# Beta as 64 rows of batch and head, and the logarithm of softplus as one polynomial

## The chip, the cores and the metric

One Trainium2 chip, one of its cores. The metric is the device time of one execution in microseconds (us). TensorE does the matrix products, VectorE (DVE in the profile) and ScalarE (ACT) the elementwise work, GpSimd (POOL) some of it, and SyncE (SP) issues the transfers.

## The reference, cut to what matters

One layer: a gated delta-rule attention with 16 heads over 4 sequences of 1024 tokens of width 512, then a mixture of experts. Only the gates matter here:

```python
g = (h @ Wf1 @ Wf2).reshape(B, T, H, NG)
g_eff = -exp(A_log)[:, None] * softplus(g + dt_bias.reshape(H, NG))
beta = sigmoid(h @ Wb)
```

`h` is the layer-normed input. Both gates are used by the recurrence that follows, one step per token: the state is multiplied by `exp(g_eff)`, and `beta` scales the correction.

## The kernel before

There are three blocks, one after the other, with a barrier between them. The **gates' stage** (the first block in `attention`, lines 155 to 449) normalises the input and makes both gates for every token. The **main loop** (from line 621) walks over 128 units of one head and one piece of tokens. The **mixture** follows.

The gates' stage goes over 8 chunks, j = 0 to 7, of 128 tokens of all 4 sequences (512 columns). Each chunk passes through the engines in this order:

- VectorE, `layer_norm(j)` (line 301): statistics per sequence (305), their combination (311), then, once ScalarE's `inverse_std(j)` (lines 369 and 371) has given the inverse deviation, the four normalising `tensor_scalar` (315).
- TensorE (426 to 449): sixteen transposes of the chunk (436); once ScalarE has copied the results into `xT` (376), four matmuls with `wb` of 128x16 (441) for the 16 beta logits, four with `wf1` (445), and after ScalarE's copy `f1_sb` (382) one with `wf2` (449). Each float32 matmul is two passes in the profile, each with a weight load of its own (x8 for four matmuls).
- ScalarE, `chunk(j)` (373): the `xT` copies, `b_exp` = exp(-logit) (380), `f1_sb`, then `decays(j-1)` (396), and z, z_abs = |z| and z_exp = exp(-|z|) (386, 388, 390). After it come `inverse_std(j+1)` and `turn_decays(j-1)` (403, 409).
- VectorE, `gates(j)` (319): beta = 1/(1 + b_exp), on 16 partitions of 512 columns (323, 326), then log(1 + z_exp) as a series in s = z_exp/(2 + z_exp): an addition (336), a division (337), two products (338, 339) and eight more steps (340 to 343), and the sum with max(z, 0) (344). Each step waits for the one before.
- GpSimd makes products of neighbouring decays in seven steps (292), and ScalarE copies them into `decay_turned`.

VectorE's order is `layer_norm(j+1)`, then `gates(j)`. SyncE, in `store(j)` (232), stores beta after the division, then `decay_turned` after ScalarE's copy (237), and between two stores it loads a chunk of input for two rounds later (244). Both stores count on one semaphore, and the division of chunk j waits for it, since it overwrites `b_out`:

```python
dve.wait_ge(scratch_stored, j * 32 + 32)
nc.vector.reciprocal(b_out[:], b_den[:]).then_inc(beta_steps, 1)
```

Thus it waits for the store of the decays of chunk j-1 too. The block ends when SyncE has seen all stores (249).

In the main loop SyncE loads, for each unit, beta of its head broadcast to 128 partitions into `beta_u` (626) and the decays (629); `beta_u` is read at lines 1084 and 1085. The order of the work of all engines in that loop is written out by hand and isn't touched.

Of the kernel before, what the change touches and what calls it, by code (L numbers as in the profile page):

```python
# [20 lines left out]
P = 128  # L21
# [40 lines left out]
def preln_delta_moe(nc, x, Wq, Wk, Wv, conv_q, conv_k, conv_v, Wf1, Wf2, Wb, A_log, dt_bias, Wg, bg,  # L62
                    norm_w, Wo, gate_W, W1, b1, W2, b2, out):
    B, T, D = x.shape
    H = A_log.shape[0]
    HC = Wq.shape[1]
    NG = Wf2.shape[1] // H
    GG = P // NG
    KC = D // P
    J = T // P  # L70
    UC = B * P
    TAPS = conv_q.shape[1]
    HALO = TAPS - 1
    LEVELS = 7
    SCALE = float(P) ** -0.5
    L2_EPS, LN_EPS = 1e-6, 1e-5
    E, _, FF = W1.shape
    FCH = [(0, 128), (128, 128), (256, FF - 256)]
    NF = len(FCH)
    assert HC == H * P and UC == 512 and H * NG == P and H % 2 == 0 and J % 2 == 0 and J > 2 and 256 < FF <= 384  # L80


    GRAIN = 2.0 ** 46
    assert 1 << LEVELS == P

    PRODUCTS = [(2 * UC - (2 * UC >> l), UC >> l) for l in range(LEVELS + 1)]
    PC = PRODUCTS[-1][0] + PRODUCTS[-1][1]

    y_scratch = nc.dram_tensor("y_scratch", [J, B, P, H, P], F32, kind="Internal").ap()
    beta_scratch = nc.dram_tensor("beta_scratch", [H, J, UC], F32, kind="Internal").ap()  # L90
    decay_scratch = nc.dram_tensor("decay_scratch", [H, NG, J, PC], F32, kind="Internal").ap()

    with ExitStack() as whole:
        bank = [whole.enter_context(nc.psum_tensor(f"bank{i}", [P, 512], F32)) for i in range(8)]
        ident = whole.enter_context(nc.sbuf_tensor("ident", [P, P], F32))
        ones = whole.enter_context(nc.sbuf_tensor("ones", [P, P], F32))
        ln_eps = whole.enter_context(nc.sbuf_tensor("ln_eps", [P, 1], F32))
        with ExitStack() as ctx:
            attention(nc, ctx, locals())
        with ExitStack() as ctx:  # L100
            mixture(nc, ctx, locals())


def attention(nc, ctx, env):
# [50 lines left out]
    with ExitStack() as c0:  # L155
# [6 lines left out]
        wf1 = sb0("wf1", [P, KC, P])  # L162
        wf2 = sb0("wf2", [P, P])
        wb = sb0("wb", [P, KC, H])
        dt_col = sb0("dt_col", [P, 1])
        alog_col = sb0("alog_col", [P, 1])
        rate_col = sb0("rate_col", [P, 1])
# [3 lines left out]
        log_var = sb0("log_var", [P, B])  # L171
        rstd = sb0("rstd", [P, B])
        f1_sb = sb0("f1_sb", [P, UC])
        b_exp = sb0("b_exp", [H, UC])
        b_den = sb0("b_den", [H, UC])
        b_out = sb0("b_out", [H, UC])
        z = sb0("z", [P, UC])
        z_abs = sb0("z_abs", [P, UC])
        z_exp = sb0("z_exp", [P, UC])
        z_s = sb0("z_s", [P, UC])  # L180
        z_s2 = sb0("z_s2", [P, UC])
        z_sum = sb0("z_sum", [P, UC])
        softplus = sb0("softplus", [P, UC])
        decay = sb0("decay", [P, PC])
# [20 lines left out]
        waits_passed0 = sem0("waits_passed0")  # L205
        decay_ready = sem0("decay_ready")
        products_ready = sem0("products_ready")
        scratch_stored = sem0("scratch_stored")
        decay_copied = sem0("decay_copied")
        turned_ready = sem0("turned_ready")  # L210
        NCONST = 5 + NG
        ATANH = [2.0 / n for n in range(1, 16, 2)]
        SP_STEPS = 4 + len(ATANH)

        block = c0.enter_context(nc.Block())

        @block.sync
        def _(sp):
            x_chunks = x.rearrange("b (j t) d -> j t b d", t=P)
            for p in range(2):  # L220
                sp.dma_start(xt[p][:], x_chunks[p]).then_inc(x_loaded[p], 16)
            sp.dma_start(wf1[:], Wf1.rearrange("(k p) f -> p k f", p=P)).then_inc(consts_loaded, 16)
            sp.dma_start(wf2[:], Wf2).then_inc(consts_loaded, 16)
            sp.dma_start(wb[:], Wb.rearrange("(k p) h -> p k h", p=P)).then_inc(consts_loaded, 16)
            sp.dma_start(dt_col[:], dt_bias.rearrange("(c o) -> c o", o=1)).then_inc(consts_loaded, 16)
            sp.dma_start(norm_w_col[:], norm_w.rearrange("(c o) -> c o", o=1)).then_inc(consts_loaded, 16)
            for g in range(NG):
                sp.dma_start(alog_col[g::NG, :], A_log.rearrange("(c o) -> c o", o=1)).then_inc(consts_loaded, 16)
            sp.sem_inc(scratch_stored, 32)
            load_head(sp, 0, 0)  # L230

            def store(j):
                sp.wait_ge(beta_steps, j * 2 + 2)
                sp.dma_start(beta_scratch[:, bass.ds(j, 1), :].rearrange("h a c -> h (a c)"),
                             b_out[:]).then_inc(scratch_stored, 16)
                sp.wait_ge(turned_ready, j + 1)
                sp.dma_start(decay_scratch.rearrange("h g j c -> (h g) j c")[:, bass.ds(j, 1), :]
                             .rearrange("h a c -> h (a c)"), decay_turned[:]).then_inc(scratch_stored, 16)

            with sp.Fori(0, J // 2 - 1) as jj:  # L240
                for p in range(2):
                    j = sp.snap(jj * 2 + p)
                    sp.wait_ge(x_transposed, j * KC + KC)
                    sp.dma_start(xt[p][:], x_chunks[bass.ds(j + 2, 1)].rearrange("a t b d -> (a t) b d")) \
                        .then_inc(x_loaded[p], 16)
                    store(j)
            for j in range(J - 2, J):
                store(j)
            sp.wait_ge(scratch_stored, 32 * (J + 1))

        @block.gpsimd
        def _(pool):
            nc.gpsimd.memset(ident[:], 0.0).then_inc(pool_steps, 1)
            pool.wait_ge(pool_steps, 1)
            nc.gpsimd.affine_select(out=ident[:], in_=ident[:], compare_op=ALU.not_equal, fill=1.0, base=0,
# [40 lines left out]
        def _(dve):  # L296
# [22 lines left out]
            def gates(j):  # L319
# [2 lines left out]
                dve.wait_ge(beta_exp_ready, j + 1)  # L322
                nc.vector.tensor_scalar(b_den[:], b_exp[:], 1.0, None, ALU.add).then_inc(beta_steps, 1)
                dve.wait_ge(beta_steps, j * 2 + 1)
                dve.wait_ge(scratch_stored, j * 32 + 32)
                nc.vector.reciprocal(b_out[:], b_den[:]).then_inc(beta_steps, 1)


# [4 lines left out]
                    dve.wait_ge(sp_vec_steps, n + k)  # L333

                dve.wait_ge(z_exp_ready, j + 1)
                chained(1, nc.vector.tensor_scalar(z_s[:], z_exp[:], 2.0, None, ALU.add))
                chained(2, nc.vector.reciprocal(z_s[:], z_s[:]))
                chained(3, nc.vector.tensor_tensor(z_s[:], z_s[:], z_exp[:], ALU.mult))
                chained(4, nc.vector.tensor_tensor(z_s2[:], z_s[:], z_s[:], ALU.mult))
                chained(5, nc.vector.tensor_scalar(z_sum[:], z_s2[:], ATANH[-1], None, ALU.mult))  # L340
                for k, c in enumerate(ATANH[-2:0:-1]):
                    chained(6 + k, nc.vector.scalar_tensor_tensor(z_sum[:], z_sum[:], c, z_s2[:], ALU.add, ALU.mult))
                chained(SP_STEPS, nc.vector.scalar_tensor_tensor(z_sum[:], z_sum[:], ATANH[0], z_s[:], ALU.add, ALU.mult))
                nc.vector.scalar_tensor_tensor(softplus[:], z[:], 0.0, z_sum[:], ALU.max,
                                               ALU.add).then_inc(softplus_ready, 1)

# [12 lines left out]
        def _(act):  # L359
            nc.scalar.preload_act_table_set("natural_log_exp_and_others")  # L360
            act.wait_ge(consts_loaded, 16 * NCONST)
            nc.scalar.activation(alog_col[:], alog_col[:], ACT.Exp).then_inc(rate_steps, 1)
            act.wait_ge(rate_steps, 2)
            act.wait_ge(pool_steps, 3)
# [8 lines left out]
            def chunk(j, first):  # L373
# [3 lines left out]
                act.wait_ge(beta_logits_done, j + 1)  # L377
                if not first:
                    act.wait_ge(beta_steps, j * 2 - 1)
                nc.scalar.activation(b_exp[:], bank[5][0:H, :], ACT.Exp, scale=-1.0).then_inc(beta_exp_ready, 1)  # L380
                act.wait_ge(f1_done, j + 1)
                nc.scalar.activation(f1_sb[:], bank[4][:], ACT.Copy).then_inc(f1_ready, 1)
                if not first:
# [14 lines left out]
            def turn_decays(j):  # L398


                act.wait_ge(products_ready, j * LEVELS + LEVELS)
                act.wait_ge(scratch_stored, j * 32 + 32)
                nc.scalar.activation(decay_turned[:], decay[:], ACT.Copy).then_inc(decay_copied, 1)
                act.wait_ge(decay_copied, j + 1)
                for l in range(1, LEVELS):
# [21 lines left out]
        def _(pe):  # L427
            pe.wait_ge(pool_steps, 2)
            pe.wait_ge(consts_loaded, 16 * NCONST)
            with pe.Fori(0, J // 2) as jj:  # L430
                for p in range(2):
                    j = pe.snap(jj * 2 + p)
# [5 lines left out]
                        last.then_inc(x_transposed, 1)  # L438
                    pe.wait_ge(xT_ready, j * KC + KC)
                    for k in range(KC):  # L440
                        last = nc.tensor.matmul(bank[5][0:H, :], wb[:, k, :], xT[:, k, bass.ds(j * UC, UC)],
                                                start=k == 0, stop=k == KC - 1)
                    last.then_inc(beta_logits_done, 1)
                    for k in range(KC):
                        last = nc.tensor.matmul(bank[4][:], wf1[:, k, :], xT[:, k, bass.ds(j * UC, UC)],
# [177 lines left out]
    @block.sync  # L623
    def _(sp):
        def load_unit(h, j, odd):
            sp.dma_start(beta_u[:], beta_scratch[bass.ds(h, 1), bass.ds(j, 1), :].rearrange("a b c -> (a b) c")
                         .to_broadcast([P, UC])).then_inc(unit_loaded.sem, 16)
            rows = decay_scratch[bass.ds(h, 1), :, bass.ds(j, 1), :].rearrange("a g b c -> (a g) (b c)")
            sp.dma_start(decay_u[odd][:], rows.unsqueeze(1).to_broadcast([NG, GG, PC])).then_inc(unit_loaded.sem, 16)

# [1141 lines left out]
```

## Time and profile before

| | us |
|---|---|
| median of 3 runs | 5943.55 (5943.12 to 5943.6) |
| the profiled execution | 5939.43 |
| its span, first to last instruction | 5937.7 |

In the profile, busy time of an engine leaves out its waits and the issuing of transfers; the column "idle before" of a group is the time its engine stood still just ahead of it, and the name behind the arrow is what ended that time. In a timeline the first column is the start and the second the duration. PE is TensorE's matmuls and PEld its weight loads, which lie beside them; the granted clock is a share of full speed.

### The profile page before, as it was taken

The page shows a single profiled execution, that of the slowest core. Times are in us where ns is not written, and L with a number is a line of the kernel's source. Part 1 is how long each engine was busy: PE and PEld are TensorE (multiplying, and loading weights), DVE is VectorE, ACT ScalarE, POOL GpSimd, SP SyncE. Part 2 cuts the span into 40 slices and gives each one's busy share as a digit, 9 for nine tenths or more (in the row PEclk, how much of TensorE's full clock was granted, in tenths as well). Part 3 has the DMA queues.
Part 4 walks back from the last instruction along what each step waited for, and adds up shares of the span by engine and source line. Part 5 has one row for each costly group of instructions (what it writes and reads, how often), then busy time and mean ns, then how long its engine had stood idle before and what let it go on. Part 6 is the DMA issues. An engine that isn't in the chain of part 4 may idle for free. (4 is left out here: it accounts for less than half of the span.)

```text
span 5937.7 us, 89715 instructions
## 1 busy us (share of the span) xinstructions
PE 5559.8 (94%) x30136; PEld 3929.1 (66%) x30136; DVE 4414.1 (74%) x9483; ACT 3017.6 (51%) x5573; POOL 1672.6 (28%) x1766
## 2 busy tenths in 40 slices
PE   4699999999999999999999999999999999899999
PEld 2377777777777777777777777777777777544444
DVE  7688888888888888888888888888888888311110
ACT  3355555555555555565555555555565555201110
POOL 2233333333333333333333333333333333000000
PEclk8799999999999999999999999999999999999999
DMA  2111110101111111101011111111111101231221
GB/s 74 45 28 36 29 37 27 35 26 36 29 36 29 36 29 29 36 29 35 27 33 29 36 29 36 29 36 29 36 29 35 27 27 29 89 108 52 82 76 48
DMA packets 183711, 235.84 MB, mean 40 GB/s; under 512 B 25048, under 2 KB 128088, under 8 KB 179168
## 3 DMA queue, kind: packets, MB, share of 16 engines
q1 hardware_dynamic: 111072, 188.22, 10.6%
q10 hardware_dynamic: 72192, 41.95, 2.3%
q8 instruction: 245, 4.01, 0.3%
q14 instruction: 202, 1.65, 0.1%
HBM read 183.75 MB, written 46.38 MB: 39 GB/s over the span
## 5 line engine op out<-in xcount | busy, mean ns | idle before, releaser
L685 PE MATMUL bank<-xT,weights 128*128 128x512 f32 x4096 | 2128.4, 607 | 35.6 <-PEq L155 35.6
L1339 POOL TENSOR_TENSOR KR<-KR,decay_u 128x256 f32<-128x256 f32 x768 | 662.9, 863 | 1752.4 <-PE bank L712 1745.8
L712 PEld LDWEIGHTS bank<-KQ,KR 128*128 128x128 f32 x7168 | 908.0, 191 | 189.1 <-issue 181.8
L965 DVE TENSOR_TENSOR KQ<-KQ,decay_u 128x512 f32<-128x512 f32 x896 | 733.2, 818 | 357.7 <-PE bank L712 357.5
L950 DVE SCALAR_TENSOR_TENSOR conv<-pre,taps,conv 128x512 f32<-128x512 f32 x1152 | 963.1, 844 | 17.9 <-ACT conv L1167 8.8
L712 PE MATMUL bank<-KQ,KR 128*128 128x128 f32 x7168 | 962.3, 277 | 4.5 <-DVE KQ L965 3.1
L987 DVE COPY_PREDICATED all_pairs<-level_mask,bank 128x256 f32<-128x256 int32 x1792 | 823.0, 525 | 0.0
L685 PEld LDWEIGHTS bank<-xT,weights 128*128 128x128 f32 x4096 | 663.8, 192 | 190.0 <-issue 167.2
L1213 ACT ACTIVATE T_inv<-bank 128x256 fp32r<-128x256 f32 x640 | 250.0, 391 | 793.0 <-PE bank L754 788.7
L754 PE MATMUL bank<-ZI,X 128*128 128x64 f32 x2560 | 431.7, 294 | 204.8 <-DVE ZI L1015 204.6
L736 PE MATMUL bank<-T_inv,pairs 128*128 128x128 f32 x1536 | 569.5, 455 | 2.6 <-ACT T_inv L1213 1.8
L754 PEld LDWEIGHTS bank<-ZI,X 128*128 128x128 f32 x2560 | 345.7, 191 | 316.0 <-DVE ZI L1015 295.7
L736 PEld LDWEIGHTS bank<-T_inv,pairs 128*128 128x128 f32 x1536 | 291.0, 190 | 368.6 <-issue 269.9
L1333 POOL TENSOR_TENSOR KR<-KR,decay_u 128x128 f32<-128x128 f32 x128 | 118.0, 922 | 1240.5 <-PE bank L712 1240.5
L1526 PE MATMUL bank<-wo,y_in 128*128 128x512 f32 x1024 | 446.4, 595 | 13.9 <-DMA wo<-in_L_attn_Wo 13.9
L1151 ACT ACTIVATE pre<-bank 128x512 f32<-128x512 f32 x384 | 227.1, 591 | 377.5 <-DVE y_rn L1064 291.2
L1177 ACT ACTIVATE silu<-conv 128x512 f32<-128x512 f32 x256 | 161.4, 630 | 456.1 <-DVE conv L950 456.1
L1351 POOL TENSOR_TENSOR squares_rest<-conv,squares 128x512 fp32r<-128x512 f32 x256 | 364.2, 1423 | 71.1 <-POOL conv L1347 71.1
L998 DVE SCALAR_TENSOR_TENSOR pairs<-bank,level_mask 128x128 fp32r<-128x128 f32 x1536 | 372.3, 282 | 0.0
L1526 PEld LDWEIGHTS bank<-wo,y_in 128*128 128x128 f32 x1024 | 193.1, 191 | 248.3 <-issue 248.1
L1015 DVE TENSOR_TENSOR ZI<-bank,ident_each 128x256 fp32r<-128x256 f32 x768 | 320.0, 417 | 32.3 <-PE bank L736 32.3
L759 PE MATMUL bank<-X,ZI 128*128 128x128 f32 x1536 | 329.6, 297 | 4.4 <-DVE ZI L1015 4.4
(168 smaller groups left out, 9089.9 us busy)
## 6 DMA issues: line engine op xcount, KB each, us to landing
decay_u<-decay_scratch SPq DMA_DIRECT2D x128, 510.0 KB
beta_u<-beta_scratch SPq DMA_DIRECT2D x128, 256.0 KB
y_scratch<-y_rn ACTq DMA_DIRECT2D x128, 256.0 KB, 2.3
y_in<-y_scratch SPq DMA_DIRECT2D x32, 1024.0 KB, 4.8
xt<-in_L_attn_hidden_states SPq DMA_DIRECT2D x8, 1024.0 KB, 5.1
x_in<-in_L_attn_hidden_states SPq DMA_DIRECT2D x32, 256.0 KB, 5.1
out<-o_out ACTq DMA_DIRECT2D x32, 256.0 KB, 2.0
w<-in_L_ffn_W SPq DMA_DIRECT2D x8, 704.0 KB, 5.0
```

Source lines behind the costliest of these rows:

```text
L685: last = nc.tensor.matmul(bank[w % 2][:], weights[par][:, w, k, :], xT[:, k, u % J * UC:(u % J + 1) * UC], start=k == 0, stop=k == KC - 1)
L712: last = nc.tensor.matmul(to[:, :, i], KR[:, cols(i)], second if i < COUPLES else second[:, :, ::-1, ::-1], start=True, stop=True)
L736: last = nc.tensor.matmul(to, pairs[:, l - 1, cols(r)], first_sides(T_inv, l, r), start=True, stop=True)
L754: last = nc.tensor.matmul(bank[5][:, half_cols(i)], X[b % 2][:, cols(i)], halves(ZI[:, cols(i % COUPLES)], l, i // COUPLES), start=True, s ...
L759: last = nc.tensor.matmul(to, ZI[:, cols(r)], second_sides(X[b % 2], l, r), start=True, stop=True)
L950: nc.vector.scalar_tensor_tensor(conv[:, w], pre[:, w, :, t:t + P], taps[par][:, w, t:t + 1], conv[:, w], ALU.mult, ALU.add).then_inc(step ...
L965: nc.vector.tensor_tensor(second_halves, second_halves, pair[:, :, 0:1].unsqueeze(1).to_broadcast([P, 2, blocks, 1 << l]), ALU.mult).then_ ...
L987: nc.vector.copy_predicated(halves(all_pairs[:, :, at], l, 1 - turned), mask[:, turned].bitcast(I32).unsqueeze(1) .to_broadcast([P, 2, UC ...
L998: last = nc.vector.scalar_tensor_tensor(halves(to, l, 1 - turned), src[:, 0, turned], 1.0 / GRAIN, mask[:, turned], ALU.mult, ALU.mult)
L1339: nc.gpsimd.tensor_tensor(firsts, firsts, second.to_broadcast([P, 2, UC >> (l + 2), 1 << l]), ALU.mult).then_inc(keys_scaled.sem, 1)
L1351: nc.gpsimd.tensor_tensor(squares_rest[:, w], conv[:, w].rearrange("p b t -> p (b t)"), squares[:, w], ALU.subtract).then_inc(squares_rest ...
L1526: last = nc.tensor.matmul(bank[j % 2][:], y_in[j % 2][:, h, :], wo[:, h, :], start=h == 0, stop=h == H - 1)
```

## The change

- The beta weights are copied four times into a cleared tensor `wb_each`: for sequence b, columns b*16 to b*16+15 hold `wb` and the other 48 are zero. For each chunk sixteen matmuls of 128 columns (4 parts of the width, 4 sequences) add up in one bank of 64 rows (sequence and head) by 128 columns, in place of four of 512 columns into 16 rows. Clearing is GpSimd's first instruction, the copies are ScalarE's first four.
- `b_exp`, `b_den` and `b_out` are 64x128, and beta lies in memory as [chunk, sequence, head, token]. The main loop reads it for each unit as four pieces of 128 tokens.
- The stores of beta count on a semaphore of their own, and the division waits for that one alone.
- log(1 + z_exp) is a polynomial of degree 11 in z_exp: one product and ten steps of multiply and add, without a division.

```diff
-    beta_scratch = nc.dram_tensor("beta_scratch", [H, J, UC], F32, kind="Internal").ap()
+    beta_scratch = nc.dram_tensor("beta_scratch", [J, B, H, P], F32, kind="Internal").ap()
...
+        wb_each = sb0("wb_each", [P, KC, B, B * H])
...
-        b_exp = sb0("b_exp", [H, UC])
-        b_den = sb0("b_den", [H, UC])
-        b_out = sb0("b_out", [H, UC])
+        b_exp = sb0("b_exp", [B * H, P])
+        b_den = sb0("b_den", [B * H, P])
+        b_out = sb0("b_out", [B * H, P])
...
-        ATANH = [2.0 / n for n in range(1, 16, 2)]
-        SP_STEPS = 4 + len(ATANH)
+        LOG1P = [1.0, -0.4999997913837433, 0.33332496881484985, -0.24986496567726135,
+                 0.19885820150375366, -0.16087622940540314, 0.12377995997667313, -0.08188040554523468,
+                 0.04100657254457474, -0.013187825679779053, 0.001986696384847164]
+        SP_STEPS = len(LOG1P)
...
-            sp.sem_inc(scratch_stored, 32)
+            sp.sem_inc(beta_stored, 16)
+            sp.sem_inc(scratch_stored, 16)
...
-                sp.dma_start(beta_scratch[:, bass.ds(j, 1), :].rearrange("h a c -> h (a c)"),
-                             b_out[:]).then_inc(scratch_stored, 16)
+                sp.dma_start(beta_scratch[bass.ds(j, 1)].rearrange("a b h t -> (a b h) t"), b_out[:]).then_inc(beta_stored, 16)
...
+            nc.gpsimd.memset(wb_each[:], 0.0).then_inc(wb_cleared, 1)
             nc.gpsimd.memset(ident[:], 0.0).then_inc(pool_steps, 1)
...
-                dve.wait_ge(scratch_stored, j * 32 + 32)
+                dve.wait_ge(beta_stored, j * 16 + 16)
                 nc.vector.reciprocal(b_out[:], b_den[:]).then_inc(beta_steps, 1)
...
-                chained(1, nc.vector.tensor_scalar(z_s[:], z_exp[:], 2.0, None, ALU.add))
-                chained(2, nc.vector.reciprocal(z_s[:], z_s[:]))
-                chained(3, nc.vector.tensor_tensor(z_s[:], z_s[:], z_exp[:], ALU.mult))
-                chained(4, nc.vector.tensor_tensor(z_s2[:], z_s[:], z_s[:], ALU.mult))
-                chained(5, nc.vector.tensor_scalar(z_sum[:], z_s2[:], ATANH[-1], None, ALU.mult))
-                for k, c in enumerate(ATANH[-2:0:-1]):
-                    chained(6 + k, nc.vector.scalar_tensor_tensor(z_sum[:], z_sum[:], c, z_s2[:], ALU.add, ALU.mult))
-                chained(SP_STEPS, nc.vector.scalar_tensor_tensor(z_sum[:], z_sum[:], ATANH[0], z_s[:], ALU.add, ALU.mult))
+                chained(1, nc.vector.tensor_scalar(z_sum[:], z_exp[:], LOG1P[-1], None, ALU.mult))
+                for k, c in enumerate(LOG1P[-2::-1]):
+                    chained(2 + k, nc.vector.scalar_tensor_tensor(z_sum[:], z_sum[:], c, z_exp[:], ALU.add, ALU.mult))
...
             act.wait_ge(consts_loaded, 16 * NCONST)
+            act.wait_ge(wb_cleared, 1)
+            for b in range(B):
+                last = nc.scalar.activation(wb_each[:, :, b, b * H:(b + 1) * H], wb[:], ACT.Copy)
+            last.then_inc(wb_ready, 1)
             nc.scalar.activation(alog_col[:], alog_col[:], ACT.Exp).then_inc(rate_steps, 1)
...
-                nc.scalar.activation(b_exp[:], bank[5][0:H, :], ACT.Exp, scale=-1.0).then_inc(beta_exp_ready, 1)
+                nc.scalar.activation(b_exp[:], bank[5][0:B * H, 0:P], ACT.Exp, scale=-1.0).then_inc(beta_exp_ready, 1)
...
-                act.wait_ge(scratch_stored, j * 32 + 32)
+                act.wait_ge(scratch_stored, j * 16 + 16)
...
                     for k in range(KC):
-                        last = nc.tensor.matmul(bank[5][0:H, :], wb[:, k, :], xT[:, k, bass.ds(j * UC, UC)],
-                                                start=k == 0, stop=k == KC - 1)
+                        for b in range(B):
+                            last = nc.tensor.matmul(bank[5][0:B * H, 0:P], wb_each[:, k, b, :],
+                                                    xT[:, k, bass.ds(j * UC + b * P, P)],
+                                                    start=k == 0 and b == 0, stop=k == KC - 1 and b == B - 1)
...
-            sp.dma_start(beta_u[:], beta_scratch[bass.ds(h, 1), bass.ds(j, 1), :].rearrange("a b c -> (a b) c")
-                         .to_broadcast([P, UC])).then_inc(unit_loaded.sem, 16)
+            sp.dma_start(by_batch(beta_u[:]), beta_scratch[j, :, h, :].unsqueeze(0).to_broadcast([P, B, P])) \
+                .then_inc(unit_loaded.sem, 16)
```

## Rows read from the trace of the kernel before

**Rows 1.** Busy time of each engine in the gates' stage and the main loop.

```profile
core 0: us, PE busy (x) PEld busy (x) DVE busy (x) ACT busy (x) POOL busy (x), PEclk, DMA share, GB/s
0.00:222.70 222.70, 99.80 (x272) 45.94 (x272) 155.32 (x217) 69.01 (x154) 39.78 (x102) 0.77 0.19 64
222.70:5080.00 4857.30, 4636.63 (x27744) 3507.05 (x27745) 4121.39 (x9014) 2852.94 (x5224) 1632.80 (x1664) 1.00 0.11 32
```

**Rows 2.** Waits in the gates' stage: us in total, times, longest.

```profile
DVE b_out L326 <- DMA decay_scratch<-decay_turned: 23.7, 7, 7.8
```

**Rows 3.** Timeline of one chunk in the middle: start, us, instruction.

```profile
78.97 1.92 DVE L315 TENSOR_SCALAR xt<-xt,mv,rstd 128x512 f32<-128x512 f32 x4 [0.60 <-ACT rstd L371]
...
80.81 0.41 DVE L323 TENSOR_SCALAR b_den<-b_exp 16x512 f32<-16x512 f32 x1
...
81.86 0.41 SPq L244 DMA_DIRECT2D xt<-in_L_attn_hidden_states  x1
...
83.79 3.34 DVE L326 RECIPROCAL b_out<-b_den 16x512 f32<-16x512 f32 x1 [2.58 <-DMA decay_scratch<-decay_turned]
...
85.48 3.60 PE L441 MATMUL bank<-xT,wb 128*16 x8 [0.86 <-ACT xT L376]
...
87.06 0.35 DVE L336 TENSOR_SCALAR z_s<-z_exp 128x512 f32<-128x512 f32 x1
...
92.75 4.33 DVE L342 SCALAR_TENSOR_TENSOR z_sum<-z_sum,z_s 128x512 f32<-128x512 f32 x6
...
98.44 2.46 DVE L305 BATCH_NORM_STATS2 stats<-xt 128x6 f32<-128x512 f32 x4
...
102.15 1.92 DVE L315 TENSOR_SCALAR xt<-xt,mv,rstd 128x512 f32<-128x512 f32 x4 [0.60 <-ACT rstd L371]
```

**Rows 4.** Timeline of the first chunk.

```profile
16.24 2.52 DVE L315 TENSOR_SCALAR xt<-xt,mv,rstd 128x512 f32<-128x512 f32 x4 [0.69 <-ACT rstd L371]
...
23.27 3.60 PE L441 MATMUL bank<-xT,wb 128*16 x8 [0.78 <-ACT xT L376]
...
30.54 0.60 ACT L382 ACTIVATE f_sb<-bank 128x512 f32<-128x512 f32 x1 [3.05 <-PE bank L445]
...
33.73 0.63 ACT L390 ACTIVATE z_exp<-z_abs 128x512 f32<-128x512 f32 x1
...
34.82 1.92 DVE L315 TENSOR_SCALAR xt<-xt,mv,rstd 128x512 f32<-128x512 f32 x4 [13.05 <-ACT rstd L371]
```

**Rows 5.** Groups of transfers by line: count, KB each, us to landing.

```profile
xt<-in_L_attn_hidden_states SPq DMA_DIRECT2D x8, 1024.0 KB, 5.1
```

**Rows 6.** Timeline of TensorE's weight loads in a unit of the main loop.

```profile
1055.73 0.97 PEld L793 LDWEIGHTS bank<-state,KQ_scan 128*128 128x128 f32 x8
1056.62 0.97 PEld L712 LDWEIGHTS bank<-KQ,KR 128*128 128x128 f32 x8
```

**Rows 7.** Costliest groups, by shape: count, busy us, mean ns, idle before.

```profile
L712 PE MATMUL bank<-KQ,KR 128*128 128x128 f32 x7168 | 962.3, 277 | 4.5 <-DVE KQ L965 3.1 <-issue 1.3
L441 PEld LDWEIGHTS bank<-xT,wb 128*16 128x16 f32 x64 | 6.1, 105 | 29.1 <-issue 29.1
L409 ACT ACTIVATE decay_turned<-decay 128x64 f32<-128x64 f32 x8 | 2.1, 263 | 0.3
```

**Rows 8.** Timeline at the start of the stage, ScalarE.

```profile
12.26 0.20 ACT L362 ACTIVATE alog_col<-alog_col 128x1 f32<-128x1 f32 x1 [10.17 <-DMA alog_col<-in_L_attn_A_log]
```

**Rows 9.** Timeline of the end of the stage.

```profile
213.60 0.69 DVE L344 SCALAR_TENSOR_TENSOR softplus<-z,z_sum 128x512 f32<-128x512 f32 x1
...
222.75 13.14 PE L685 MATMUL bank<-xT,weights 128*128 128x512 f32 x24 [35.63 <-PEq L155]
```

**Rows 10.** Timeline of the beta matmuls of chunks 5 and 6.

```profile
132.00 5.49 PE L441 MATMUL bank<-xT,wb 128*16 x8 [0.86 <-ACT xT L376]
...
155.23 5.82 PE L441 MATMUL bank<-xT,wb 128*16 x8 [0.87 <-ACT xT L376]
```

**Rows 11.** Busy time and granted clock while chunk 6's beta matmuls ran.

```profile
155.20:161.00 5.80, 5.77 (x9) 1.00 (x9) 5.73 (x4) 0.00 (x0) 0.00 (x0) 0.61 0.23 79
```

**Rows 12.** Timeline of one unit: beta's load and its use.

```profile
1031.20 0.33 SPq L626 DMA_DIRECT2D beta_u<-beta_scratch  x1
...
1067.16 0.42 DVE L1084 TENSOR_TENSOR KR<-silu,beta_u 128x256 f32<-128x256 f32 x1
```

More of the change, by code:

```diff
@@ L179, in attention @@
         z_exp = sb0("z_exp", [P, UC])
-        z_s = sb0("z_s", [P, UC])
-        z_s2 = sb0("z_s2", [P, UC])
         z_sum = sb0("z_sum", [P, UC])
@@ L207, in attention @@
         products_ready = sem0("products_ready")
+        beta_stored = sem0("beta_stored")
         scratch_stored = sem0("scratch_stored")
+        wb_cleared = sem0("wb_cleared")
+        wb_ready = sem0("wb_ready")
         decay_copied = sem0("decay_copied")
@@ L248, in _ @@
                 store(j)
-            sp.wait_ge(scratch_stored, 32 * (J + 1))
+            sp.wait_ge(beta_stored, 16 * (J + 1))
+            sp.wait_ge(scratch_stored, 16 * (J + 1))
         @block.gpsimd
         def _(pool):
+            nc.gpsimd.memset(wb_each[:], 0.0).then_inc(wb_cleared, 1)
             nc.gpsimd.memset(ident[:], 0.0).then_inc(pool_steps, 1)
@@ L429, in _ @@
             pe.wait_ge(consts_loaded, 16 * NCONST)
+            pe.wait_ge(wb_ready, 1)
             with pe.Fori(0, J // 2) as jj:
```

## The prediction

> **What bounds the kernel now.** I first cut the span at the barriers [rows 1]. The change has its work in the first 222.7 us, 3.7% of the span. There TensorE is busy for 99.8 us and VectorE for 155.3, so the stage is no matter of TensorE's throughput; the main loop, where TensorE is busy for 4637 of 4857 us, runs the same arithmetic after the change and touches it only through the load of beta.
>
> Next come the waits of the stage [rows 2]: the division that writes beta stood still for 23.7 us in 7 rounds, each time until the store of the previous chunk's decays had landed. Then the timeline of a chunk in the middle [rows 3]: one normalisation starts at 78.97 and the next at 102.15, so a chunk takes **23.18 us**. VectorE fills that from end to end, apart from the 2.58 us ahead of the division and 0.60 ahead of the normalisation. VectorE, with that wait, sets the pace of a chunk.
>
> What would set it otherwise is seen in the first chunk [rows 4], where VectorE has no gates to make: from the start of one normalisation (16.24) to the next (34.82) the chunk goes through transposes, beta matmuls, the two products of the decay, z and z_exp, and back to the inverse deviation: 18.58 us. In the middle the part ahead of the beta matmuls is shorter, 85.48 - 78.97 = 6.51 [rows 3]; the rest, 34.82 - 23.27 = 11.55 [rows 4]. So this second ring, through TensorE and ScalarE, takes **18.06 us** and lies 5.1 us under VectorE's. It is what comes next once VectorE gets faster.
>
> **The change, part by part.** *Beta on VectorE.* From b_den to the step after the division 87.06 - 80.81 = 6.25 us go by [rows 3]. The division takes 3.34 us for 512 columns on 16 partitions; for 128 columns on 64 I take a quarter, 0.84, and for the addition, the two starts and the own wait 0.4: 1.25 us. The wait on the decays' store goes; the one left, for the previous beta store, is for a transfer issued about a chunk earlier. This saves 5.0 us (bounds 4.5 to 5.4).
>
> *The logarithm.* From the first step to the next statistics 98.44 - 87.06 = 11.38 us [rows 3]. Afterwards one tensor_scalar, 0.39 with its gap as the first step has, then ten steps and the final sum at 4.33/6 = 0.72: 0.39 + 11 x 0.72 = 8.31. This saves 3.07 us.
>
> VectorE then needs, per chunk, 1.84 for the normalisation, 1.25, 8.31, and 3.71 from the statistics to the next normalisation [rows 3]: 15.1 us. That is below 18.06, so VectorE leaves the path; of the 8.1 us saved on it at most 5.1 count, and the exact costs of both edits matter only in the last chunk.
>
> *What lies on the second ring.* The decay of ScalarE (line 396) comes between f1_sb and z. The softplus that it wants is done 1.84 + 1.25 + 8.31 = 11.4 us after a normalisation starts; f1_sb starts at 6.51 + (30.54 - 23.27) = 13.8 [rows 3, 4], so it is ready 2.4 us early. SyncE's queue: the input load waits behind the decays' store and is issued 81.86 - 78.97 = 2.9 us after the normalisation [rows 3]; with 5.1 to landing [rows 5] the chunk is there at 8.0, and the statistics want it at 11.4. Both stay hidden, with 2.4 and 3.4 us to spare; if that cover goes, the rest shows once per chunk.
>
> *Sixteen matmuls for four.* This is on the ring. Eight passes of 512 columns took 3.60 us [rows 3]. Now there are 32 passes of 128 columns, each behind a weight load of 64 columns. The trace has no such shape; the nearest is the main loop, where bursts of 8 passes of 128 columns with full 128-column loads follow each other: two neighbouring bursts start 0.89 us apart [rows 6], 0.111 a pass, with 277 ns for a single pass [rows 7]. So 31 x 0.111 + 0.277 = 3.72, **0.12 us more** per chunk. That is the lower end. The upper end: if load and product don't overlap. A 16-column load takes 0.105 [rows 7], a 128-column one 0.97 - 7 x 0.111 = 0.19 [rows 6]; with 0.14 for 64 columns, a pass is 0.25 and the stage 8.0, 4.4 us more. I take the lower, as its row has the same pass width and a larger load.
>
> *At the start.* ScalarE's four copies come ahead of the exponential of A_log at 12.26 [rows 8], for whose result VectorE waits before its first statistics, so they shift everything. A copy of 128x64 takes 263 ns by itself [rows 7]: at most 1.05, at least half of that where they overlap; I take 0.70. GpSimd's clearing is hidden: its constants are wanted much later.
>
> *The main loop.* Beta's load is split into pieces of 512 bytes. It is issued at 1031.20, and its first reader starts at 1067.16 [rows 12]: 36 us of cover. I cost it at nothing.
>
> **The sum,** in starts of the normalisation: chunk 0 at 16.24 + 0.70 = 16.94; chunk 1 after 18.58 + 0.12, at 35.64; six rounds of 18.06 + 0.12 = 18.18 bring chunk 7 to 144.72. Its z_exp starts 6.51 + (33.73 - 23.27) + 0.12 = 17.09 later, at 161.81, and ends at 162.44. Here VectorE is on the path again: 0.39 + 10 x 0.72 = 7.59 to the start of the last softplus, at 170.03. From there to the first matmul of the main loop it took 222.75 - 213.60 = 9.15 us [rows 9], and nothing in that changes. The main loop starts at 179.2 rather than 222.75: **43.6 us earlier**.
>
> One correction. In chunks 5 and 6 the beta matmuls took 5.49 and 5.82 us rather than 3.60 [rows 10], with a granted clock of 0.61 over the second [rows 11], so partly at 1.2 GHz rather than 2.4, after a pause of TensorE. Under VectorE's ring that was free; now it would be paid. I leave two such chunks in, 1.89 + 2.22 = 4.1 us, and get 39.5. Against the profiled execution, 5939.4, this gives 5899.9; the median of the runs lies 4.1 above that execution, so the forecast is 5904 us.
>
> **The rivals.**
>
> *Weight loads in the open.* Four times as many loads, each paid in full: 8 chunks x 4.4 = 35 us come back, and 43.6 + 1 - 35 - 4.1 leaves a gain of 5: 5938, no change. With the full 128-column load a chunk would even pass 23.18. For it: each short pass has a new load. Against it: the 0.111 us between passes of the same width [rows 6]. The Trainium skill has this rule on the page "TensorE: Matmul & The Clock Gate", part 3, The mechanism: a weight load overlaps with running matmuls only where their row groups differ. These loads use all rows, and by that rule this rival would be the forecast; the bursts of the main loop, also on all rows, speak against it.
>
> *The clock stays low.* If in all eight chunks TensorE enters the beta matmuls at 1.2 GHz, as in chunks 5 and 6, it costs 8 x 2.05 = 16.4 rather than 4.1: 5916. For it: the pauses between chunks stay. Against it: six of eight chunks were at full clock, and the pauses get shorter.
>
> *A late load of beta* makes it slower. The mechanism is line 626 in the main loop: four times as many pieces of a quarter of the size. It decides from the point where the landing takes over 36 us after issue; then each further microsecond is paid in 127 units, and 0.5 us over would give a loss of 64 against 39.5: 5968. For it: nothing but the smaller pieces. Against it: the 1 MB load needs 5.1 us [rows 5], this one is a quarter of that.
>
> That the wait only moves is the last way to fail: beta's store is behind the decays' store in SyncE's queue. But it is issued once beta is made, and the wait for it comes a full chunk later.
>
> **How the numbers follow.** The forecast has 0.74, the low clock 0.14, the loads in the open 0.08, the late load 0.04. The forecast's own range runs from no low-clock chunk (4 us less, 5900) and copies at half (5899) to another two chunks or a microsecond per chunk of waits among the three engines (5912). To leave out at most 0.2 in all, the range takes in the low clock too: 5897 to 5918. This kernel's measurement tells about 0.2%, 12 us, from no change. Faster by more holds for the forecast and the low clock: 0.88; within it the loads in the open: 0.08; slower the late load: 0.04.
>
> **What would show it.** In the profile after, the normalisations should start 18 to 18.5 us apart, with VectorE idle ahead of them until ScalarE's inverse deviation; no wait of the beta division on a transfer; 32 short passes in 3.7 us; the first matmul of the main loop near 180 to 184; and the time from there to the end unchanged. Beta passes 0.2 us or more apart, normalisations still 22 us or more apart, or a longer main loop would make the prediction wrong.

## The result, and the profile after

The changed kernel takes **5920.97 us** (median of 6 runs, 5914.45 to 5924.72), the kernel before 5942.03 beside it: a ratio of 0.9963 with a 95% interval of 0.995 to 0.9976. It is faster by 21 us, where 39.5 were forecast, and its time lies 3 us above the forecast's range. The profiled execution took 5922.23 us, with a span of 5920.5.

What was to happen on VectorE did. The timeline of VectorE in one chunk in the middle, after the change (start, duration, instruction, idle time just before it), against [rows 3]:

```profile
117.63 1.92 DVE L324 TENSOR_SCALAR xt<-xt,mv,rstd 128x512 f32<-128x512 f32 x4 [6.08 <-ACT rstd L379]
119.46 0.21 DVE L332 TENSOR_SCALAR b_den<-b_exp 64x128 f32<-64x128 f32 x1
119.80 0.94 DVE L335 RECIPROCAL b_out<-b_den 64x128 f32<-64x128 f32 x1
120.67 0.35 DVE L345 TENSOR_SCALAR z_sum<-z_exp 128x512 f32<-128x512 f32 x1
...
128.94 2.47 DVE L314 BATCH_NORM_STATS2 stats<-xt 128x6 f32<-128x512 f32 x4
...
138.12 1.92 DVE L324 TENSOR_SCALAR xt<-xt,mv,rstd 128x512 f32<-128x512 f32 x4 [6.08 <-ACT rstd L379]
```

From the addition to the step after the division it takes 120.67 - 119.46 = 1.21 us (forecast 1.25), with no wait on a transfer, and the logarithm takes 128.94 - 120.67 = 8.27 (forecast 8.31). VectorE now stands idle for 6.08 us ahead of each normalisation, until ScalarE's inverse deviation: it no longer sets the pace of a chunk. But two normalisations lie 138.12 - 117.63 = **20.49 us** apart, and 18.18 were forecast.

Where the difference sits is seen on TensorE. Its timeline for the first three chunks after the change (transposes, then beta):

```profile
19.56 3.68 PE L445 MATMUL bank<-ident,xt 128*128 128x128 f32 x16 [19.56 <-DVE xt L324]
...
24.02 3.70 PE L451 MATMUL bank<-xT,wb_each 128*64 x32 [0.78 <-ACT xT L384]
...
37.64 3.67 PE L445 MATMUL bank<-ident,xt 128*128 128x128 f32 x16 [4.48 <-DVE xt L324]
...
42.17 6.04 PE L451 MATMUL bank<-xT,wb_each 128*64 x32 [0.86 <-ACT xT L384]
...
58.14 3.68 PE L445 MATMUL bank<-ident,xt 128*128 128x128 f32 x16 [4.48 <-DVE xt L324]
...
62.69 6.03 PE L451 MATMUL bank<-xT,wb_each 128*64 x32 [0.87 <-ACT xT L384]
```

In chunk 0 the 32 passes take 3.70 us, as forecast (3.72). In each of the seven others they take 6.02 to 6.06. The stretches of the third chunk, transposes and then beta (the last three numbers of a line are the granted clock, the share of the DMA engines and GB/s):

```profile
58.10:62.60 4.50, 3.68 (x16) 3.28 (x16) 4.20 (x8) 2.39 (x4) 0.00 (x0) 0.50 0.79 248
62.60:68.60 6.00, 5.92 (x32) 5.79 (x32) 5.79 (x9) 0.00 (x0) 0.00 (x0) 0.59 0.22 82
```

TensorE pauses 4.48 us ahead of the transposes, does them at 0.50, that is at 1.2 GHz, and goes through most of its beta passes at that level too (0.59 over the whole stretch). By their durations it does so in every chunk from 1 to 7: the low clock that the forecast allowed for two.

The end of the stage, against [rows 9]:

```profile
186.32 0.69 DVE L348 SCALAR_TENSOR_TENSOR softplus<-z,z_sum 128x512 f32<-128x512 f32 x1
...
195.55 1.19 PE L696 MATMUL bank<-xT,weights 128*128 128x512 f32 x1 [19.03 <-PEq L155]
```

The main loop starts at 195.55 us, 27.2 earlier than before; 39.5 was forecast. The missing 12.3 are, worked out, the low clock in five more chunks than allowed for. A slow chunk's beta passes cost 6.04 - 3.70 = 2.34 us, and 7 x 2.34 - 4.1 = 12.3. The rest of the span, 5937.7 - 222.75 = 5714.95 us before, took 5920.5 - 195.55 = 5724.95: **10.0 us longer**, where the forecast had it unchanged. Of these, 7.5 lie between the last unit's first use of beta and the first matmul of the mixture, the drain of the main loop: 88.5 us after, 81.0 before. That stretch before the change (busy time of each engine, then the granted clock):

```profile
5049.00:5130.00 81.00, 58.96 (x350) 47.13 (x351) 40.41 (x90) 33.93 (x60) 8.80 (x9) 0.85 0.14 47
```

and after it:

```profile
5024.30:5112.80 88.50, 66.29 (x351) 52.05 (x351) 40.37 (x89) 34.23 (x60) 8.52 (x9) 0.77 0.13 44
```

The same instructions, with VectorE and ScalarE busy for the same time, and a lower granted clock: 0.77 against 0.85.

### The profile page after: what moved, and what is told of

Read it like the earlier page. It is cut to its first block and busy times, and to the rows that moved or that the text cites. A ratio compares the mean times of both kernels' runs of the same rounds, so it can differ in the third digit from the quotient of the medians.

```text
span 5920.5 us, 90189 instructions
## 1 busy us (share of the span) xinstructions
PE 5583.8 (94%) x30328; PEld 3974.2 (67%) x30328; DVE 4370.1 (74%) x9475; ACT 3016.3 (51%) x5577; POOL 1675.8 (28%) x1767
```

## The experiments

"Start" is the start of the main loop in the experiment's profile, and a ratio is to the kernel before, run beside it.

**E1, the changed kernel once more**, no edit.

> The changed kernel once more. Clock theory (TensorE enters the beta matmuls of chunks 1 to 7 at 1.2 GHz, after the pause ahead of the transposes, and the extra us on the main loop come from the clock in its drain): the same 6.0 us for the 32 passes in seven chunks, the main loop's start at 195 to 196 us again, but the time from there to the end anywhere from 5714 to 5725 us. Load theory (beta's load in four pieces slows the main loop): that time again 5725 us, 10 us over the kernel before. Median by both: 5915 to 5923 us.

The median is 5921.43, the ratio 0.9962 (0.9948 to 0.9975), the start 195.6. The beta passes of chunks 1 to 7 take 6.02 to 6.09 us, and the drain takes 88.7 us. The low clock in seven chunks is no chance of one execution. For the late 10 us this run does not tell the theories apart.

**E2, TensorE kept busy in the pause.**

```diff
                     nc.tensor.matmul(bank[6][:], wf2[:], f1_sb[:], start=True, stop=True).then_inc(f2_done, 1)
+                    for _ in range(5):
+                        nc.tensor.matmul(bank[7][:], wf2[:], f1_sb[:], start=True, stop=True)
```

> The changed kernel with five more 128x512 products with wf2 into an unused bank after each chunk's last product, so that TensorE does not pause before the next transposes. Clock theory: the 32 beta passes take 3.7 us in all eight chunks, normalisations start 17.3 to 18.3 us apart, the main loop starts at 174 to 181 us, median 5900 to 5908 us. Pass theory (a short pass behind a 64-column load costs 0.19 us whatever the clock): 6.0 us stay in seven chunks, start at 195 us or later, median 5921 us or more.

The median is **5890.87**, the ratio 0.9912 (0.9899 to 0.9926), the start 170.6. The timeline of TensorE in its third chunk:

```profile
56.50 1.96 PE L445 MATMUL bank<-ident,xt 128*128 128x128 f32 x16 [0.19 <-DVE xt L324]
59.50 3.70 PE L451 MATMUL bank<-xT,wb_each 128*64 x32 [1.03 <-ACT xT L384]
```

and the granted clock there:

```profile
56.50:59.40 2.90, 1.96 (x16) 1.73 (x16) 2.68 (x5) 2.06 (x4) 0.00 (x0) 1.00 0.65 201
59.40:63.10 3.70, 3.60 (x32) 3.47 (x32) 3.52 (x6) 0.00 (x0) 0.00 (x0) 1.00 0.77 276
```

With the pause down to 0.19 us and the clock at 1.00, the same 32 passes take 3.70 us, and the transposes 1.96 rather than 3.68. Normalisations are 16.62 us apart. The pass theory falls and the clock theory holds. Spacing, start and median lie below what it gave, as I had not counted that the transposes had been slow all along. Chunk 0, with no pause filled ahead of it, took 5.96 us for beta in this execution.

**E3, the change without its 64 rows.**

```diff
-                        for b in range(B):
-                            last = nc.tensor.matmul(bank[5][0:B * H, 0:P], wb_each[:, k, b, :],
-                                                    xT[:, k, bass.ds(j * UC + b * P, P)],
-                                                    start=k == 0 and b == 0, stop=k == KC - 1 and b == B - 1)
+                        last = nc.tensor.matmul(bank[5][0:H, :], wb[:, k, :], xT[:, k, bass.ds(j * UC, UC)],
+                                                start=k == 0, stop=k == KC - 1)
...
-        b_out = sb0("b_out", [B * H, P])
+        b_out = sb0("b_out", [H, UC])
...
-                sp.dma_start(beta_scratch[bass.ds(j, 1)].rearrange("a b h t -> (a b h) t"), b_out[:]).then_inc(beta_stored, 16)
+                sp.dma_start(beta_scratch[:, bass.ds(j, 1), :].rearrange("h a c -> h (a c)"), b_out[:]).then_inc(beta_stored, 16)
```

with the old layout and the old load, and without the clearing and the copies.

> The change without its 64 rows: beta on 16 rows of 512 columns with four matmuls, the old layout and load; own semaphore and polynomial stay. Clock theory: the eight long passes also enter at 1.2 GHz and take 5.4 to 6.1 us in most chunks, normalisations about 20.5 us apart, the main loop's start at 193 to 197 us, median 5917 to 5924 us: the 64 rows are worth nothing. Pass theory: 3.6 us in most chunks, normalisations 18.1 us apart, start near 178 us, median 5904 us.

The median is 5916.17, a little under what the clock theory gave, the ratio 0.9954 (0.994 to 0.9967), the start 196.9. The granted clock in its third chunk, transposes and then the eight long passes:

```profile
59.60:64.10 4.50, 3.68 (x16) 3.28 (x16) 4.33 (x4) 2.39 (x4) 0.00 (x0) 0.50 0.83 271
64.10:70.10 6.00, 5.92 (x9) 1.03 (x9) 5.73 (x9) 0.00 (x0) 0.00 (x0) 0.60 0.17 64
```

The long passes are slowed in the same way (5.76 to 6.06 us in all eight chunks), normalisations lie 20.35 to 20.48 us apart, and the stage is 1.3 us longer than in E1, since here chunk 0 was slow too (5.76 us for beta). The median is 5 us lower than E1's all the same, with a drain of 84.0 us against 88.7. In the change as it stands the 64 rows bring nothing.

**E4, the layout and the load of beta alone**, on the kernel before.

```diff
-    beta_scratch = nc.dram_tensor("beta_scratch", [H, J, UC], F32, kind="Internal").ap()
+    beta_scratch = nc.dram_tensor("beta_scratch", [J, B, H, P], F32, kind="Internal").ap()
...
-                sp.dma_start(beta_scratch[:, bass.ds(j, 1), :].rearrange("h a c -> h (a c)"),
-                             b_out[:]).then_inc(scratch_stored, 16)
+                sp.dma_start(beta_scratch[bass.ds(j, 1)].rearrange("a b h t -> h (a b) t"),
+                             b_out[:].rearrange("h (b t) -> h b t", b=B)).then_inc(scratch_stored, 16)
...
-            sp.dma_start(beta_u[:], beta_scratch[bass.ds(h, 1), bass.ds(j, 1), :].rearrange("a b c -> (a b) c")
-                         .to_broadcast([P, UC])).then_inc(unit_loaded.sem, 16)
+            sp.dma_start(by_batch(beta_u[:]), beta_scratch[j, :, h, :].unsqueeze(0).to_broadcast([P, B, P])) \
+                .then_inc(unit_loaded.sem, 16)
```

> The kernel before with the new memory layout of beta alone: stored and, in the main loop, loaded in pieces of 128 tokens. Load theory: the time from the main loop's start to the end is 5725 us rather than 5715, median 5950 to 5954 us. Clock theory: the load stays hidden; the start at 222 to 224 us and the median within 4 us of the kernel before, 5938 to 5946 us.

The median is 5942.55, the ratio 1.0001 (0.9992 to 1.001), the start 223.0. The load theory falls: the load in pieces stays hidden. In this profile too the drain is longer than in the kernel before, 86.0 us at a granted clock of 0.79, though its median is that of the kernel before.

**E5, the polynomial alone**, on the kernel before: the lines of the change that begin with `chained`, and `LOG1P`.

> The kernel before with the polynomial alone; the division of beta still waits for the decays' store. Both rings theory (VectorE's ring falls by 3.1 us to 20.1, just under the 20.4 us that the ring through TensorE takes at the low clock): normalisations 20.1 to 20.7 us apart; the last chunk still waits for the store, so the main loop starts at 200 to 207 us, median 5920 to 5930 us. If the two edits simply added up, this one alone would give only 8 x 3.1 = 25 us and the semaphore the rest: by that the start is at 198 us.

The median is 5917.91, the ratio 0.996 (0.9946 to 0.9974), the start 199.8. Start and median lie just below what the theory of both rings gave, and 198 by plain addition is too near to tell by the start. What tells is the spacing. VectorE's timeline, chunks 1 to 3:

```profile
35.12 1.92 DVE L317 TENSOR_SCALAR xt<-xt,mv,rstd 128x512 f32<-128x512 f32 x4 [13.04 <-ACT rstd L368]
...
52.91 1.91 DVE L317 TENSOR_SCALAR xt<-xt,mv,rstd 128x512 f32<-128x512 f32 x4 [0.79 <-ACT rstd L368]
57.80 3.34 DVE L328 RECIPROCAL b_out<-b_den 16x512 f32<-16x512 f32 x1 [2.65 <-DMA decay_scratch<-decay_turned]
73.22 1.91 DVE L317 TENSOR_SCALAR xt<-xt,mv,rstd 128x512 f32<-128x512 f32 x4 [0.80 <-ACT rstd L368]
```

Two things lengthen the second gap, 20.31 us, against the first, 17.79: the beta passes took 5.85 us rather than 3.60, and the division waits 2.65 us for the decays' store, where in the first gap there was no earlier store to wait for. So these two gaps don't tell the rings apart. The later ones do, beside E3: there the division has no such wait, and still normalisations lie 20.35 to 20.48 us apart, here 20.40 to 20.47. The wait only takes the place of idle time ahead of the normalisation, 3.34 to 3.48 us in E3 and 0.82 to 1.01 here, where the kernel before had 0.60. So ScalarE's result comes last, not the division, but only by 0.2 to 0.4 us.

**E6, the semaphore alone**, on the kernel before: `beta_stored`, and nothing else.

> The kernel before with a semaphore of its own for beta's stores, and nothing else. Both rings theory: VectorE's ring falls by the wait, 2.6 to 2.8 us, to 20.4 to 20.6, level with the other ring at the low clock: normalisations 20.3 to 20.8 us apart, the main loop starts at 197 to 203 us, median 5917 to 5926 us, nearly as much as both edits together. If the wait only moved to another place, normalisations stay over 22 us apart and the median over 5936 us.

The median is 5922.08, the ratio 0.9966 (0.9952 to 0.9979), the start 201.8. VectorE's timeline:

```profile
78.34 1.92 DVE L318 TENSOR_SCALAR xt<-xt,mv,rstd 128x512 f32<-128x512 f32 x4 [0.60 <-ACT rstd L374]
80.17 0.41 DVE L326 TENSOR_SCALAR b_den<-b_exp 16x512 f32<-16x512 f32 x1
80.71 3.34 DVE L329 RECIPROCAL b_out<-b_den 16x512 f32<-16x512 f32 x1
...
99.06 1.91 DVE L318 TENSOR_SCALAR xt<-xt,mv,rstd 128x512 f32<-128x512 f32 x4 [0.60 <-ACT rstd L374]
```

The wait is gone and has not moved; the spacing is 20.72 us, set by VectorE, which stands idle for only 0.60 us ahead of the normalisation. So either edit alone brings 22 to 26 us, and both together 25.5 (E3): each takes VectorE's ring down to about the length of the other at the low clock, and what is saved beyond that is lost. In chunks 5 to 7 of this profile the beta passes took 3.60 us, and the spacing stayed the same, as it must where VectorE sets it.

**E7, E2 without the 64 rows.**

> E2 without the 64 rows: beta on 16 rows of 512 columns, own semaphore, polynomial, and five more products after each chunk. The ring through TensorE then takes 16.6 us as in E2, VectorE's 1.84 + 4.1 + 8.3 + 3.7 = 17.9. If the 64 rows count once TensorE is kept busy, normalisations start 17.7 to 18.2 us apart, the main loop at 176 to 183 us, median 5897 to 5906 us, some 10 us over E2. If they still count for nothing, 16.6 us apart and 5888 to 5893 us.

The median is 5895.12, the ratio 0.992 (0.9906 to 0.9933), the start 175.1. VectorE sets the pace again, with 0.60 ahead of the normalisation only:

```profile
70.34 1.92 DVE L322 TENSOR_SCALAR xt<-xt,mv,rstd 128x512 f32<-128x512 f32 x4 [0.60 <-ACT rstd L373]
...
87.94 1.92 DVE L322 TENSOR_SCALAR xt<-xt,mv,rstd 128x512 f32<-128x512 f32 x4 [0.60 <-ACT rstd L373]
```

They lie 17.60 us apart, against 16.62 in E2: now the 64 rows count, by 4.5 us at the start of the main loop. That is less than the 10 expected, also because E2's chunk 0 had been slow by 2.3 us; spacing, start and median came out below what was expected of them.

**E8, E2 with fourteen more products after the last chunk**, and **E11, the same once more.**

> E2 with fourteen more products after the last chunk, so that TensorE is busy for most of the time up to the main loop. Clock theory: the main loop still starts at 170 to 171 us, but its first 512-column passes start 0.43 us apart rather than 0.85, and beta's first reader comes 19 to 21 us after the loop's start rather than 22.4; median 1 to 4 us under E2, 5886 to 5890 us. Rival: the first passes are slow for another reason (weights or code not yet there): 22.4 us stay.

> E8 once more, beside E10: the main loop starts at 168 to 169 us, median 5879 to 5888 us.

E8 has a median of **5882.68**, below what was expected of it, and a ratio of 0.9901 (0.9886 to 0.9916); E11 has 5887.83 and 0.9908 (0.9893 to 0.9923). Both are faster than the kernel before and the changed one. Weight loads at the start of E8's main loop:

```profile
168.98 0.19 PEld L700 LDWEIGHTS bank<-xT,weights 128*128 128x128 f32 x1 [0.24 <-issue]
169.41 0.19 PEld L700 LDWEIGHTS bank<-xT,weights 128*128 128x128 f32 x1 [0.24 <-issue]
```

and of the changed kernel's:

```profile
196.54 0.34 PEld L696 LDWEIGHTS bank<-xT,weights 128*128 128x128 f32 x1 [0.52 <-issue]
197.39 0.34 PEld L696 LDWEIGHTS bank<-xT,weights 128*128 128x128 f32 x1 [0.52 <-issue]
```

They are 0.43 us apart rather than 0.85, and beta's first reader comes 19.5 us after the start rather than 22.6. So the loop's first passes had been slow by the clock, and the rival (weights or code not yet there) falls. The start itself is 168.5, two earlier than E2's, whose chunk 0 had been slow. The two executions of this same program also bear on the drain. E8:

```profile
4991.10:5072.10 81.00, 58.98 (x351) 47.20 (x351) 40.35 (x89) 33.97 (x60) 8.52 (x9) 0.85 0.14 47
```

E11:

```profile
4990.90:5079.30 88.40, 66.15 (x350) 52.02 (x350) 40.39 (x90) 34.23 (x60) 8.53 (x9) 0.76 0.13 44
```

The same program drained once in 81.0 us at 0.85 and once in 88.4 at 0.76. Over all thirteen profiles the drain goes with its clock: 81.0 to 81.5 us at 0.85 (the kernel before, E2, E5, E8, E9, E10), 84.0 at 0.81 (E3), 86.0 to 86.3 at 0.79 (E4, E6, E7), 88.4 to 88.7 at 0.76 or 0.77 (the changed kernel, E1, E11).

**E9, the five products in the kernel before**, without the change.

> The kernel before with the five extra products after each chunk and none of the change. Both rings theory: TensorE's ring gets shorter but VectorE's 23.2 us still set the pace from chunk 2 on, so the main loop starts at 220 to 223 us and the median is within 5 us of the kernel before: a faster clock is worth nothing until VectorE is off the path. If keeping TensorE busy were a gain by itself, the start is below 212 us and the median below 5932 us.

The median is 5941.81, the ratio 1.0 (0.9991 to 1.0009), the start 222.9. The products are worth nothing while VectorE sets the pace: in a middle chunk the division still waited 2.74 us, and normalisations lay 23.2 to 23.5 us apart from chunk 2 on. In these longer rounds they did not close the pause, either: 3.29 to 5.67 us of it were left in chunks 2 to 7, and the transposes there took 3.30 to 3.68 us. So this run shows what the products are worth there, and not what a full clock would be.

**E10, E8 without the 64 rows**, on the chip of E11.

> E8 without the 64 rows, on the same chip as E8 once more. VectorE's ring of 17.6 us (as in E7) against 16.6: the main loop starts at 172 to 174 us, 4 to 5 us after E8, and the median is 3 to 7 us over E8's. If the 64 rows count for nothing, within 1.5 us of E8.

The median is 5893.05, the ratio 0.9919 (0.9905 to 0.9932), 5.2 us over E11 in the median, as expected. The start is 174.7 against E11's 168.4, a little more than expected: six rounds of 17.60 against 16.62 us make most of it. Once TensorE is kept busy the 64 rows are worth 5 to 6 us.

## Why the prediction was wrong

- **The bound, VectorE with the wait on the decays' store,** was right: E6 takes the wait alone away and gains 22 us. That the second ring comes next was right too: VectorE waits for it in every chunk after the change.
- **The costs on VectorE** were right to 0.05 us in their sums. Within beta's part that is luck: the division took 0.94 us and not a quarter of 3.34, and what lies around it 0.27 and not 0.4. They were of little weight, as the forecast says: E5 and E6 show that the two edits overlap almost wholly.
- **Sixteen matmuls for four, 3.72 us,** was right where the clock is up (3.70 in chunk 0, and in chunks 1 to 7 of E2). Weight loads stay behind the passes: in E2's row, 3.47 us of loads and 3.60 of passes lie in the same 3.70 us, and 32 passes, each with its load on all rows, took 0.10 us more than eight long ones. The Trainium skill ("TensorE: Matmul & The Clock Gate", part 3, The mechanism) has the rule that a weight load overlaps with running matmuls only where their row groups differ. This measurement differs from that rule.
- **The step that failed is the correction: "I leave two such chunks in, 1.89 + 2.22 = 4.1 us".** It was seven chunks, 16.4 us. The mechanism was named, as the rival of the low clock, but I took its frequency from one execution of a stage paced by VectorE. Even there it is not fixed: E4 and E9, paced by VectorE too, had three slow chunks and E6 had five. The forecast's "six of eight chunks were at full clock" held for the beta passes alone; the transposes took 3.32 to 3.68 us in all eight. So the first chunk of before, from which the ring's 18.06 us came, had transposes at 1.2 GHz and beta at 2.4.
- **Why it came so often:** once this ring sets the pace, the rounds are alike: 4.48 us without work, transposes at 0.50, beta at about 0.6. E2 shows the cause by taking the pause away. "The pauses get shorter" did happen, 4.48 us against 7.2 to 10.0 in chunks 2 to 7 of before, and did not help. Nor is a pause in each round enough for slow beta passes: in E6, chunks 5 to 7 had 3.60 us after pauses of 5.39 to 7.13. What decides whether the clock rises before the beta passes or in them stays open. The same page of the Trainium skill, section HAM oscillation — how this bites in real kernels, says that a loop in which TensorE waits in every round can be slowed in every round anew. The trace agrees for the changed kernel, with 6.02 to 6.06 us seven times over.
- **The rival's own sum, 5916,** lies within the spread of the runs, and its 16.4 us are what came, but by luck: it had eight chunks at 2.05 us, and there were seven at 2.34.
- **"The time from there to the end unchanged"** failed too, by 10.0 us between the two profiled executions. In the medians it is about 6: the gain is 21 us where the start gives 27.2. With this term right the median would have been near 5915, inside the range. E4 speaks against beta's load: with it alone the kernel takes as long as before, and 4803.5 us lie between the first and the last use of beta. For the 7.5 us of the drain, E8 and E11 show the same program with either length, each with its clock. Of the other 2.5 us, 2.2 lie between these two uses (4806.2 us against 4804.0 before); with the same load E1 and E2 have 4806.7 and 4806.8, E8 and E11 4803.1 and 4802.9. What these hang on was not tried apart. What decides on which clock an execution drains stays open, and chance alone is not a likely answer: median less start is 5725 to 5726 us for the changed kernel and E1, and 5714 to 5720 for the kernel before and the ten others, E2, E8 and E11 with the same 64 rows and load among them (each start is that of one profile).
- **The late load of beta,** the rival on the slower side, did not occur: E4 shows it hidden. The wait did not move, either.

## What to carry to other kernels

When one ring of work comes off the path, take the next one's length at the clock that TensorE will have in that ring, not at the one of a round that happened to be quick; a stage in which it pauses every round can run at 1.2 GHz every round. Two edits that shorten the same ring don't add up beyond the next ring, so measure each alone before crediting either. Where TensorE waits for others in the ring that sets the pace, filler products into a spare bank can be worth more (30 us here) than the edits that made that ring the bound, and nothing at all (E9) while another engine sets the pace.

## What the runs showed of the hardware

Transposes of 128x128 took 1.96 us for sixteen at a granted clock of 1.00 and 3.68 at 0.50. The store of beta landed after 4.5 us (median) from 64 partitions in the changed kernel and after 1.6 from 16 before, hidden in both cases. In a middle chunk it was issued 0.7 us behind the load of 1024 KB of input after the change, and 5.4 behind it before; E3's, from 16 partitions and 3.0 us behind that load, landed after 2.2. How much of the difference is the partitions was not tried apart. The division of VectorE took 0.94 us for 128 columns on 64 partitions against 3.34 for 512 on 16.
